# The order of the semaphore waits ahead of an instruction, in a two-layer attention and a recurrence on one core

**Profiler page.** The page is one execution under the profiler, slowest core; times in us unless marked ns, Lnnn a source line. Parts: engine busy times, 40 slices in busy tenths (PEclk is TensorE's granted clock), DMA queues, the critical chain, the costliest instruction groups (busy, mean ns, idle before and its releaser), DMA issues. The chain is left out here.

```text
span 2018.8 us, 85472 instructions
## 1 busy us (share of the span) xinstructions
PE 1851.9 (92%) x37678; PEld 1265.0 (63%) x37678; DVE 1146.6 (57%) x3363; ACT 797.0 (39%) x2195; POOL 391.1 (19%) x862
## 2 busy tenths in 40 slices
PE   5989999999999999988899999999999999999974
PEld 2334444444444444444898888888888888888761
DVE  4767575666666676632355555555555555555567
ACT  0556565656555555624222222222222222222224
POOL 0121212021211212110131122221222211222113
PEclk7899999999999999988999999999999999999995
DMA  5644433515161524040200000000000000000002
GB/s 143 225 136 140 121 110 96 140 54 172 56 172 49 170 72 122 2 147 14 101 13 12 12 12 12 10 8 12 13 12 13 6 11 12 13 12 12 5 3 84
DMA packets 65521, 127.65 MB, mean 63 GB/s; under 512 B 15545, under 2 KB 22201, under 8 KB 61556
## 3 DMA queue, kind: packets, MB, share of 16 engines
q1 hardware_dynamic: 62076, 121.35, 20.5%
q0 software_dynamic: 3072, 0.82, 0.2%
HBM read 77.56 MB, written 37.85 MB: 57 GB/s over the span
## 5 line engine op out<-in xcount | busy, mean ns | idle before, releaser
L416 DVE TENSOR_REDUCE mx<-MX 128x1 f32<-128x512 f32 x768 | 486.6, 684 | 200.1 <-PE MX L536 199.7
L962 PE MATMUL gate<-whh,state 128*8 128x128 f32 x16384 | 499.1, 273 | 65.4 <-DVE state L878 64.2
L962 PEld LDWEIGHTS gate<-whh,state 128*8 128x8 f32 x16384 | 424.2, 91 | 133.8 <-DVE state L878 130.2
L472 ACT ACTIVATE pr<-ST 128x512 f32<-128x512 f32 x768 | 411.8, 600 | 172.9 <-PE ST L556 172.5
L962 PE MATMUL pg<-whh,state 128*8 128x128 f32 x8192 | 273.6, 273 | 0.7 <-issue 0.7
L910 ACT ACTIVATE rg<-pre 128x32 f32<-128x32 f32 x256 | 58.8, 230 | 535.3 <-DVE pre L858 535.3
L856 DVE STREAM_TRANSPOSE trn<-gate 128x128 f32<-128x128 f32 x256 | 81.2, 317 | 330.5 <-PE gate L962 330.5
L536 PE MATMUL MX<-K,Q 51*128 51x512 f32 (+1 forms) x768 | 243.8, 463 | 15.3 <-DMA Q<-d_rows 9.9
L556 PE MATMUL ST<-Q,K 53*128 53x512 f32 (+1 forms) x768 | 243.0, 485 | 12.2 <-ACT pr L472 12.1
L556 PEld LDWEIGHTS ST<-Q,K 53*128 53x128 f32 (+1 forms) x768 | 99.5, 187 | 211.2 <-ACT pr L472 120.8
L962 PEld LDWEIGHTS pg<-whh,state 128*8 128x8 f32 x8192 | 226.0, 90 | 1.5 <-issue 1.4
(11 more groups left out here) (185 smaller groups left out, 1879.3 us busy)
## 6 DMA issues: line engine op xcount, KB each, us to landing
d_q<-hi_q SPq DMA_DIRECT2D x32, 256.0 KB, 3.4
d_q<-lo_q SPq DMA_DIRECT2D x32, 256.0 KB, 4.7
d_k<-hi_k SPq DMA_DIRECT2D x32, 256.0 KB, 3.7
d_k<-lo_k SPq DMA_DIRECT2D x32, 256.0 KB, 4.5
K<-d_k SPq DMA_DIRECT2D x64, 128.0 KB
Q<-d_q SPq DMA_DIRECT2D x64, 128.0 KB
K<-d_k SPq DMA_DIRECT2D x16, 512.0 KB
Q<-d_q SPq DMA_DIRECT2D x16, 512.0 KB
```

The lines of the kernel that those rows point to most:

```text
L416: dve.reduce_max(mx[:, u, col:col + 1], bank[:, :], AX.X).then_inc(mx_red, 1)
L472: act.activation(pr[:, kc % 2, i], ST[n % 3][:, :], ACT.Exp, scale=SCALE[UNITS[w][0]]).then_inc(exped, 1)
L962: last = pe.matmul(bank[32 * j:32 * j + B, lo:hi], held[q][:, c, :], whh[:, c, o + lo:o + hi], start=first, stop=done)
```

**Timings so far.**

- median of 3 runs: 2021.22 us (2017.73 to 2022.86)
- span of the profiled execution: 2018.8 us
- the profiled execution's own time: not listed apart from its span
- PE busy: 1851.9 us (92%)
- DVE busy: 1146.6 us (57%)
- ACT busy: 797.0 us (39%)
- scans of the state (VectorE), L878: 512, mean 246 ns
- z sigmoids (ScalarE), L915: 512, mean 224 ns
- exponentials (ScalarE), L472: 768, mean 600 ns
- score products (TensorE), L556: 768, mean 485 ns

**Reference program.**

```python
x = x + _L0_cond_ref(x, cond_2048, Wq, Wk, Wv, b)      # softmax attention, 16 heads of 16
x = x + _L1_cond_ref(x, cond_2048, Wq, Wo)             # softmax attention, 8 heads of 32
x = x + _L2_cond_ref(cond_2048, x, W_ih, W_hh, b_ih, b_hh)   # the GRU below
x = x + _L3_cond_ref(x, 1, rms_weight, cond_2048, Wk, Wo, ln_gamma, ln_beta)

def cell(h, x):
    gi = x @ W_ih + b_ih
    gh = h @ W_hh + b_hh
    i_r, i_z, i_n = jnp.split(gi, 3, axis=-1)
    h_r, h_z, h_n = jnp.split(gh, 3, axis=-1)
    r = jax.nn.sigmoid(i_r + h_r)
    z = jax.nn.sigmoid(i_z + h_z)
    n = jnp.tanh(i_n + r * h_n)
    h_new = (1.0 - z) * n + z * h
    return (h_new, h_new)
```

**Change tried.** The waits ahead of some instructions are written in another order. No wait is taken away, no work moves; one wait (`fin_mm` ahead of the product in `finish`) is written a second time.

```diff
@@ finish (VectorE) @@
-                wait(dve, fin_mm, "finish", (u,), b)
                 if L == 0:
+                    wait(dve, fin_mm, "finish", (u,), b)
                     inverse(b, u, y[:, :, :, 16])
                 wait(dve, rden, "finish", (u,), b)
+                wait(dve, fin_mm, "finish", (u,), b)
@@ back (VectorE) @@
+                    wait(dve, back_mm, "back", (0, m), b)
                     dve.wait_ge(xres_in, 16 * (b + 1))
-                    wait(dve, back_mm, "back", (0, m), b)
@@ score and av (ScalarE) @@
+                act.wait_ge(st_mm, n)
                 wait_count(act, av_mm, number["av", (w, kc), b] - 2)
-                act.wait_ge(st_mm, n)
                 act.activation(pr[:, kc % 2, i], ST[n % 3][:, :], ACT.Exp, ...
...
+                wait(act, av_mm, "av", (w, kc), b)
                 wait_count(act, fin_mm, number["raw", (w, kc), b] - 1)
-                wait(act, av_mm, "av", (w, kc), b)
                 act.copy(raw[:], AV[:, :]).then_inc(raw_ev, 1)
@@ av (TensorE) @@
+                wait(pe, exped, "score", (w, kc, 3), b)
                 if kc == 0:
                     wait_count(pe, raw_ev, number["raw", (w, KC - 1), b] - 1)
                     if L == 1:
                         wait_count(pe, rawd_ev, number["rawd", (w, KC - 1), b] - 1)
                     wait(pe, v_ev, "values", (L, 1), b)
-                wait(pe, exped, "score", (w, kc, 3), b)
@@ the step of the recurrence (VectorE) @@
-                    dve.wait_ge(s_n, t + 1)
-                    if t > 1:
-                        dve.wait_ge(s_acc, t - 1)
                     for a in range(2):
                         dve.wait_ge(s_z[a], t + 1)
+                        if a == 0:
+                            dve.wait_ge(s_n, t + 1)
+                            if t > 1:
+                                dve.wait_ge(s_acc, t - 1)
                         dve.tensor_tensor_scan(state[:, 1 - q, ...
```

**After the run.** The kernel now needs 1.2% less time.

| | before | after |
|---|---|---|
| median | 2019.47 us (2013.76 to 2022.86, 4 runs) | 1992.86 us (1992.10 to 1996.84, 4 runs) |
| ratio after / before | | 0.9879, 95% interval 0.9859 to 0.9899 |
| span of the profiled execution | 2018.8 us | 1991.1 us (its own time 1992.88) |
| first scan at | 976.1 us | 970.1 us |
| first scan of the first step to first scan of the last | 984.0 us | 963.3 us |

By the ratio, the kernel became 24.4 us faster (1.21% of 2019.5; the interval reaches from 20 to 28 us); the two medians differ by 26.6 us. The fourth run of the kernel before, at 2013.76 us, moved its median from 2021.2 to 2019.5 us. Of the 27.7 us between the two profiled executions, 20.7 us lie in the recurrence, 6.0 us before it and 1.0 us behind it.

The account below looks back on a forecast made before the run. The prediction took the recurrence's ring of a step, where TensorE waits for the scan and the scan for the z sigmoid, as the bound. 2021.2 - 18 (recurrence) - 1.5 (attention) = 2001.7; predicted 2002 us, range 1995 to 2012.

Parts of the forecast that it names:

- both terms of the sum: Recurrence, 216 steps at 0.085 us, 18 us; attention, 24 waits of TensorE for exponentials at 0.06 us, 1.5 us.
- Which wait is carried: At scan and tmp: the instruction carries the wait written first; a late other wait delays the start about 0.09 us.
- The size for each step: Scan of the recurrence: 0.13 - 0.04, about 0.09 us saved a step; 0.085 us used in the sum.
- The number of steps: Recurrence: TensorE idles for the first scan in 216 of 256 steps, 64.2 us; shortening these saves 18 us.
- The attention: Stretch with exponentials: they start sooner, TensorE waits for them 24 times, 11.2 us; 1.5 us saved, other waits below 0.5 us.
- The other side: Scan: the last written wait is carried, so the change adds 216 x 0.09 us, about 2040 us; slower by over 0.3%: 0.04.

**Why the prediction was right.**

The forecast was 2002 us, 19.5 us less than the 2021.2 us before, with a range of 1995 to 2012 us. Measured were 24.4 us less by the ratio. The direction and the mechanism were right; both terms of the sum were too small, and the median of 1992.9 us lies 2 us below the range. Of the 9 us between it and the forecast, just under 2 are the start, whose median is 2019.5 us with the fourth run.

The main cause is shown: an instruction carries the wait that is written first, and the scan of the state now carries the wait that comes true last, for the z sigmoid. The scan had started 129 ns after its sigmoid's end and now starts 32 ns after it; the median step of the recurrence fell from 3.832 to 3.735 us, so by the same 97 ns. With the scan's order alone changed, the kernel took 1999.4 us against 2017.6 us (ratio 0.9909), three quarters of the whole.

- **Which wait is carried.** The prediction read it from two instructions of one step: the product tmp (r times the turned products of gate N), whose late wait was written first, started 0.03 us after it, the scan, whose late wait was written last, 0.13 us after. Right. Turning tmp's two waits round moved its start from 34 to 104 ns, and a needless wait written ahead of the turn of Z moved that from 66 to 137 ns, while the same wait written behind left it at 65 ns. The Trainium skill says in Perfetto Trace Analysis, Identifying Dependency Chains, that instructions waiting on multiple engines may have EventSemaphore instructions "inserted prior to the instruction with additional wait conditions". The trace agrees: before the change it has 256 such records on VectorE's queue at the line of the sigmoid's wait. That these hold the waits written behind the first is shown by the built program and by these runs.
- **The size for each step.** Forecast 0.085 to 0.09 us, measured 97 ns. The forecast took it as one price for a wait that isn't carried, but there are steps in it: with the sigmoid's wait written between the other two the scan started 87 ns after it, not 129, and the step was 3.788 us. The wait instruction ahead of the scan holds two waits; the late one costs 55 ns when it is taken second and 97 ns when it is taken first.
- **The number of steps.** The prediction counted the 216 steps in which the trace names a wait of TensorE for the scan: 18 us. That list holds waits of more than 0.15 us; some idle time stood ahead of TensorE's first product in 225 steps. The recurrence fell by 20.7 us between the two profiles. One pair of profiles is a rough measure: over the four traced kernels with the old step of 3.83 us it took 981.9 to 984.0 us, and over six with the step of 3.73 us 958.4 to 968.2 us, 21.1 us less on average. By timing the scan alone was worth 18.4 us (15 to 22). So this term was too small by some 3 us by the traces; the timed interval covers the 18 us as well as the 21 us.
- **Steps beyond the median.** All 255 distances at 97 ns would be 24.7 us; 4.0 us of that went to steps that last longer than the median (their sum rose from 6.9 to 10.9 us). Nearly all of this rise lies behind the sixteenth step, where 21 steps are more than 0.1 us too long, against 4 before; in 13 of the 21 TensorE stood still for nothing the profile shows, mostly in its filler products (0.3 us in the recurrence before, 4.7 us after). TensorE's idle time ahead of its first product had been 0.25 us a step; it is 0.15 us now. That the smaller reserve lets such stalls through is not tested by itself, but they go with it: the filler's stalls took 1.9 to 10.2 us in the six traced kernels with the step of 3.73 us, and 0.6 us at most in seven with 3.79 to 3.83 us; the exception is the one with a needless wait on TensorE (3.82 us a step, 3.0 us). What stops the filler stays open.
- **The attention.** This term of the sum was mis-sized: 1.5 us for the exponentials and under 0.5 us for all other edits. With every edit but the scan's the kernel took 2014.2 us against 2018.7 us, ratio 0.9978 (0.9968 to 0.9987), so 4.4 us. The price was right (exponentials 97 to 37 ns after their products, 60 ns), the count was not. The step that failed was to count only the 24 waits of TensorE for exponentials that the trace names. TensorE's advance up to its 768 score products (the time from the start of the instruction before each to its own start, summed) took 2.6 us less with the exponentials' order alone, while its idle time just ahead of them fell by 0.7 us (12.16 to 11.42): most of the gain is not in waits that the trace shows. And the copies of AV, the products with the values, were missed: 48 of them started 123 ns after their products before and 68 ns after them now, and with the edits beside the exponentials alone that advance took 1.9 us less. Which of those edits made the 1.9 us was not taken apart, and by timing alone (ratio 0.9987, 0.9973 to 1.0001) they are not clear of nothing.
- **The other side.** The rival that the prediction named, that the last written wait is the carried one and the change costs 19 us, would have shown a step of about 3.92 us. The step is 3.735 us.

**What to carry to other kernels.**

Where an instruction has several waits, write first the one that comes true last: the wrong order cost an instruction 55 to 101 ns on VectorE, 55 to 60 on ScalarE and 91 on TensorE. On the chain that sets the step's time most or all of that went into the step. Off it the median step didn't change: tmp started 70 ns later, and the slack behind it took that up. To find the places, take the median distance from the end of the last producer to the start of the instruction that it releases: the carried waits measured here on VectorE and ScalarE lie between 32 and 68 ns, the others between 87 and 167 ns. The size of the gap alone doesn't settle it, since it also depends on the two engines (from TensorE to VectorE a carried wait takes 66 ns, from ScalarE to VectorE 32 ns); the built program tells which wait is carried. An extra wait behind the carried one, true by then, cost nothing in the two places tried (the turn of Z 65 ns with it and 66 ns without, the scan 32 ns with its two others and without), so there was no gain in taking such waits out.

**What the runs showed that was not expected.**

A wait instruction can hold two waits and takes them in turn, which makes several prices for one late wait: at the scan 32, 87 and 129 ns from the sigmoid's end, at the turn of Z 66, 137 and 167 ns from the products' end (first carried; then uncarried, taken second at the scan and alone in its wait instruction at the turn; last uncarried and taken first of two).

One needless wait ahead of TensorE's first product cost more than its 91 ns. The kernel took 2031.6 us in its one run, 39 us more than the changed kernel, and the recurrence 1000.2 us, 36.9 us more. The median step, 81 ns longer, explains 21 us of that; the other 16 us are steps beyond the median, beside which TensorE's stalls for nothing the profile shows rose from 6.0 to 18.8 us (those of the products for gate Z from 0.3 to 9.7 us). What they are stays open.

The stretch before the recurrence varies by several microseconds with the same attention code: the first scan came at 970.8, 976.1 and 977.8 us in three kernels. A few microseconds of the attention can't be read from two profiles. Of the 6.0 us by which the change moved the first scan, the timing holds 4.4 us, and so do the traces taken together: over nine kernels with the new attention the first scan came at 967.4 to 973.8 us, 4.3 us earlier on average than over the three with the old.
